# A new order of stages in the five engine calendars of a token, attention and quantized-output kernel

**Profiler page.** How to read it: one execution, slowest core, us unless ns; L and a number is a source line. 1 busy time by engine, 2 the same in 40 slices (tenths; PEclk the granted TensorE clock), 3 DMA queues, 4 the chain that set the end, 5 groups by cost and what they waited for, 6 DMA issues and landing times.

```text
span 255.1 us, 7709 instructions
## 1 busy us (share of the span) xinstructions
PE 225.4 (88%) x3226; PEld 165.5 (65%) x3226; DVE 208.3 (82%) x438; ACT 87.4 (34%) x181; POOL 187.9 (74%) x98
## 2 busy tenths in 40 slices
PE   5999977988998999999899999998969937888925
PEld 5989544765774776858567758585736725567914
DVE  1058792899968989989999998999999999994831
ACT  6405673005330401538512024576002045100270
POOL 5815059999999999970999999519999999700051
PEclk9999999999999999999999999999999995799985
DMA  5483246220347411006540041165301400110002
GB/s 165 121 264 84 72 151 190 76 71 15 78 136 170 162 44 42 4 6 176 140 141 0 5 130 37 43 167 132 122 0 45 147 20 3 41 44 3 0 1 82
DMA packets 19443, 21.24 MB, mean 83 GB/s; under 512 B 2417, under 2 KB 13905, under 8 KB 19409
## 3 DMA queue, kind: packets, MB, share of 16 engines
q1 hardware_dynamic: 18640, 18.65, 24.4%
q0 software_dynamic: 768, 2.11, 3.2%
HBM read 14.98 MB, written 5.77 MB: 81 GB/s over the span
## 4 chain that ended last, share of the span: by engine, by line
PE 60%; DVE 21%; issue 7%; DMA 5%; ACT 3%; POOL 3%; SPq 0%; DVEq 0%; ACTq 0%; POOLq 0%
PE scr L914 9%; PE y_ps L1048 8%; PE w_ps L1031 7%; DVE zz L832 6%; PE y_ps L994 5%; PE scr L904 5%; PE scr L967 5%; PE scr L891 4%; PE scr L928 4%; PE scr L868 3%; PE scr L943 3%; POOL uu L434 3%; DVE e_hg L803 2%; PE q_ps L994 2%; DMA k_sb<-k_far 2%
## 5 line engine op out<-in xcount | busy, mean ns | idle before, releaser
L434 POOL TENSOR_TENSOR uu<-vg,kk 128x1024 f32<-128x1024 f32 x64 | 150.8, 2390 | 25.0 <-DMA vg<-v_far 24.9
L832 DVE TENSOR_TENSOR zz<-e_hg,q_ps 128x1524 f32<-128x1524 f32 x32 | 55.3, 1729 | 0.0
L803 DVE TENSOR_TENSOR_SCAN e_hg<-decay,w_ps 128x512 f32<-128x512 f32 x32 | 39.0, 1218 | 6.8 <-PE w_ps L1031 5.9
L1031 PE MATMUL w_ps<-uu,comb 128*32 128x128 f32 x1024 | 36.3, 284 | 1.1 <-POOL uu L434 1.1
L1031 PEld LDWEIGHTS w_ps<-uu,comb 128*32 128x32 f32 x1024 | 28.4, 114 | 10.0 <-issue 7.5
L1048 PE MATMUL y_ps<-zz,coll 128*32 128x128 f32 x768 | 28.3, 281 | 5.7 <-DVE zz L832 5.7
L1048 PEld LDWEIGHTS y_ps<-zz,coll 128*32 128x32 f32 x768 | 19.6, 111 | 18.6 <-issue 8.8
L385 POOL DMA_INDIRECT tok_dom<-in_table,ids_sb x16 | 15.5, 966 | 13.4 <-DVE tok_dom L632 7.4
L393 POOL TENSOR_TENSOR tok_dom<-tok_dom,bf 128x1024 f32<-128x1024 f32 x4 | 8.7, 2185 | 21.3 <-ACT tmp_b L522 21.3
L818 DVE TENSOR_TENSOR zz<-e_hg,q_ps 128x512 f32<-128x512 f32 x32 | 21.8, 681 | 0.3 <-issue 0.3
L505 ACT ACTIVATE y_t<-y_ps 128x512 f32<-128x512 f32 x8 | 4.8, 596 | 39.4 <-PE y_ps L1048 39.1
(11 more groups left out here) (113 smaller groups left out, 360.8 us busy)
## 6 DMA issues: line engine op xcount, KB each, us to landing
vg<-v_far SPq DMA_DIRECT2D x32, 256.0 KB, 3.8
v_far<-v_sb SPq DMA_DIRECT2D x8, 256.0 KB, 2.4
out_h<-tok_dom SPq DMA_DIRECT2D x8, 256.0 KB, 2.2
k_far<-kk SPq DMA_DIRECT2D x12, 128.0 KB, 2.6
k_sb<-k_far SPq DMA_DIRECT2D x4, 384.0 KB, 5.2
wexp<-in_w_exp SPq DMA_DIRECT2D x1, 256.0 KB, 2.8
tok_dom<-in_table,ids_sb POOLq DMA_INDIRECT x16, 2.9
wproj<-in_w_proj SPq DMA_DIRECT2D x1, 256.0 KB, 2.8
```

What stands on the lines that cost most here:

```text
L434: pool.tensor_tensor(uu[:, g % NU, two], v_of.to_broadcast(shape), k_of.to_broadcast(shape), ALU.mult).then_inc(s_u, 1)
L803: dve.tensor_tensor_scan(states(g).rearrange("p a m -> p (a m)"), decay[:, NA * n:NA * (n + 1)].rearrange("p a m -> p (a m)"), w.rearrange ...
L832: dve.tensor_tensor(z, e.to_broadcast(shape), q.to_broadcast(shape), ALU.mult).then_inc(s_z, 1)
L1031: last = pe.matmul(w_ps[32 * hp:32 * hp + 32, g % NW, a], comb[:, NA * n + a, hp], uu[:, g % NU, hp, a], start=True, stop=True, skip_group ...
```

**Timings so far.**

| what | value |
|---|---|
| median of three runs | 257.23 us (256.53 to 257.84) |
| the profiled execution, its span | 256.91 us, 255.1 us |
| PE busy | 225.4 us (88%) |
| VectorE (DVE) busy | 208.3 us (82%) |
| GpSimd (POOL) busy | 187.9 us (74%) |
| ScalarE (ACT) busy | 87.4 us (34%) |
| VectorE busy in 40 to 60 us | 14.71 of 20 us |
| VectorE busy in 150 to 200 us | 47.81 of 50 us |
| granted TensorE clock in 10 to 20 us and in 210 to 220 us | 1.00 and 0.52 |

**Computes.**

```python
# B, S = 2, 1024; DIM 256; 8 domains x 32 expansions; 16 heads of 16 x 16; all float32
h = emb_table[x]                                  # token layer
# for tokens whose domain_map entry is d >= 0:
h = h + 0.1 * (h @ W_exp[d].T) @ W_proj[d].T
# attention layer, h = h + attn(layernorm(h)):
q, k, v = split(layernorm(h) @ Wqkv_w.T + Wqkv_b);  k = k * d ** -0.5
retention = 1 - sigmoid(Lambda_raw)
state = retention * state + Gamma * outer(v_t, k_t)   # step over t, for every head
y_t = (W_static + state) @ q_t
h = h + y @ out_w.T + out_b
# last layer: rows of layernorm(h) and of the weight are rounded to 127 levels
h = h + (round(xhat / xs) @ round(w / ws).T) * xs * ws + ffn_bias
```

**Change tried.** The text of the calendars is new; no stage is rewritten. The diff is cut to slot -1 and the first slots after it, where most is moved. At the start TensorE wakes 10 times and 8 more in the calendar, the wakes between base_t and xhat_t are gone, and expand 0.0 comes before dom. ScalarE scales the k bias (b_scale) ahead of dom 0.0, and the output bias rows (bo_hi, bo_mid, bo_lo) stand behind more of v, k and q. VectorE has w_comb between mask 0.0 and mask 0.1, and w_amax between stat1 0.0 and rstd1 0.0. SyncE writes and reads back k of chunk 0 at group 4 (before: 3 and 5). GpSimd gathers chunk 1 without first waiting for corr 0.1. Later slots are shifted by a few places, for instance scaled 0.1 from 56 to 53, fix 0.1 stays at 28 and fix 1.0 goes from 47 to 54.

```diff
-WAKE = 18
+WAKE = 10
...
 PE_CALENDAR = """
-    -1: base_t 0.0, base_t 0.1, wake 0.4, dom 0.0, expand 0.0, expand 0.1, corr 0.0, corr 0.1, wake 0.16, xhat_t 0.0,
-    wake 0.8, xhat_t 0.1, wake 0.3, v 0.0, k 0.0, q 0.0, v 0.1, k 0.1, base_t 1.0, q 0.1; 0: dom 1.0; 1: base_t 1.1,
...
+    -1: wake 0.8, base_t 0.0, base_t 0.1, expand 0.0, dom 0.0, expand 0.1, corr 0.0, corr 0.1, xhat_t 0.0, wake 0.10,
+    xhat_t 0.1, v 0.0, k 0.0, q 0.0, v 0.1, k 0.1, base_t 1.0, q 0.1; 0: dom 1.0; 2: base_t 1.1, expand 1.0, expand
...
 ACT_CALENDAR = """
-    -1: sigmoid 0.0, base_t 0.0, domain 0.0, base_t 0.1, dom 0.0, w_scale 0.0, sqrt1 0.0, xhat 0.0, sqrt1 0.1, xhat_t
-    0.0, xhat 0.1, xhat_t 0.1, bo_hi 0.0, w_round 0.0, v 0.0, bo_mid 0.0, b_scale 0.0, k 0.0, bo_lo 0.0, q 0.0, v 0.1,
...
+    -1: sigmoid 0.0, base_t 0.0, base_t 0.1, domain 0.0, b_scale 0.0, dom 0.0, w_scale 0.0, sqrt1 0.0, xhat 0.0, sqrt1
+    0.1, xhat_t 0.0, xhat 0.1, xhat_t 0.1, v 0.0, k 0.0, q 0.0, bo_hi 0.0, v 0.1, bo_mid 0.0, k 0.1, w_round 0.0,
...
 DVE_CALENDAR = """
-    -1: w_ret 0.0, mask 0.0, mask 0.1, stat1 0.0, rstd1 0.0, stat1 0.1, rstd1 0.1, w_amax 0.0, w_comb 0.0, bo_less
-    0.0, bo_less2 0.0, w_int 0.0, w_coll 0.0, w_lag 0.0; 1: mask 1.0, qk 0.0; 2: mask 1.1; 5: stat1 1.0, gv0 0.0, gv1
...
+    -1: w_ret 0.0, mask 0.0, w_comb 0.0, mask 0.1, stat1 0.0, w_amax 0.0, rstd1 0.0, stat1 0.1, rstd1 0.1, w_coll 0.0,
+    bo_less 0.0, w_lag 0.0, bo_less2 0.0, w_int 0.0; 1: mask 1.0, qk 0.0; 3: mask 1.1; 5: stat1 1.0, gv0 0.0, gv1 0.0;
...
 SP_CALENDAR = """
-    -1: copy_v 0.0; 2: copy_v 0.1; 3: copy_k 0.0; 5: read_k 0.0; 8: copy_v 1.0; 10: copy_k 1.0, copy_v 1.1; 11: read_k
...
+    -1: copy_v 0.0; 1: copy_v 0.1; 4: copy_k 0.0, read_k 0.0; 7: copy_v 1.0; 8: copy_k 1.0; 9: read_k 1.0; 12: copy_v
...
 POOL_CALENDAR = """
-    -1: gathers 0.1, gathers 0.0, decays 0.0, gathers 2.0, after 0.1, gathers 1.1, gathers 1.0; 24: gathers 2.1; 26:
...
+    -1: gathers 0.1, gathers 0.0, decays 0.0, gathers 2.0, gathers 1.0, gathers 1.1; 20: after 0.1; 24: gathers 3.0,
...
```

More of the change, by code:

```diff
@@ L59 @@
 PE_CALENDAR = """
-    -1: base_t 0.0, base_t 0.1, wake 0.4, dom 0.0, expand 0.0, expand 0.1, corr 0.0, corr 0.1, wake 0.16, xhat_t 0.0,
-    wake 0.8, xhat_t 0.1, wake 0.3, v 0.0, k 0.0, q 0.0, v 0.1, k 0.1, base_t 1.0, q 0.1; 0: dom 1.0; 1: base_t 1.1,
-    expand 1.0; 3: expand 1.1; 4: w_t 0.0; 6: corr 1.0, pair0 0.0, pair1 0.0; 8: corr 1.1; 10: w_row 0.0; 11: fix 0.0;
-    14: xhat_t 1.0; 15: xhat_t 1.1; 17: v 1.0, k 1.0; 18: w_t 0.1; 21: v 1.1; 23: k 1.1; 24: pair1 0.1; 27: pair0 0.1;
-    28: fix 0.1; 30: q 1.0; 31: base_t 2.0, base_t 2.1; 32: dom 2.0; 35: expand 2.0, expand 2.1; 37: pair0 1.0; 39:
@@ L65 @@
[L65 to L69, removed]
@@ L70 @@
-    2.1; 101: pair0 3.0; 104: q 3.1; 107: pair1 3.0, attn 2.0; 109: attn 2.1; 111: fix 3.0; 116: xq_t 2.0, ffn 2.0;
-    120: xq_t 2.1; 122: ffn 2.1; 123: pair0 3.1; 124: pair1 3.1; 128: fix 3.1; 130: wake 3.10; 139: attn 3.0, attn
-    3.1, wake 3.20, xq_t 3.0, ffn 3.0, xq_t 3.1, ffn 3.1, wake 3.6
+    -1: wake 0.8, base_t 0.0, base_t 0.1, expand 0.0, dom 0.0, expand 0.1, corr 0.0, corr 0.1, xhat_t 0.0, wake 0.10,
+    xhat_t 0.1, v 0.0, k 0.0, q 0.0, v 0.1, k 0.1, base_t 1.0, q 0.1; 0: dom 1.0; 2: base_t 1.1, expand 1.0, expand
@@ new lines @@
+    1.1, w_t 0.0; 6: corr 1.0, pair0 0.0; 7: pair1 0.0; 8: corr 1.1; 11: w_t 0.1, w_row 0.0; 12: fix 0.0; 15: xhat_t
+    1.0, xhat_t 1.1; 17: v 1.0, k 1.0; 19: v 1.1; 21: k 1.1; 24: pair1 0.1; 27: pair0 0.1; 28: q 1.0, fix 0.1; 31:
+    base_t 2.0, base_t 2.1; 35: dom 2.0, expand 2.0, expand 2.1; 38: pair0 1.0; 39: corr 2.0; 41: q 1.1; 42: corr 2.1,
+    pair1 1.0; 43: attn 0.0; 44: xhat_t 2.0, attn 0.1; 46: xhat_t 2.1; 47: v 2.0, v 2.1; 49: k 2.0; 51: k 2.1; 54: fix
+    1.0, xq_t 0.0, ffn 0.0; 56: xq_t 0.1, ffn 0.1; 58: q 2.0, pair0 1.1; 59: pair1 1.1; 62: fix 1.1; 63: base_t 3.0,
@@ new lines @@
+    base_t 3.1; 67: dom 3.0, expand 3.0, expand 3.1; 70: pair0 2.0; 71: corr 3.0; 72: q 2.1; 74: corr 3.1, pair1 2.0;
+    75: attn 1.0; 76: xhat_t 3.0, attn 1.1; 78: xhat_t 3.1; 79: v 3.0, v 3.1; 81: k 3.0; 83: k 3.1; 86: fix 2.0, xq_t
+    1.0, ffn 1.0; 88: xq_t 1.1, ffn 1.1; 90: q 3.0, pair0 2.1; 91: pair1 2.1; 94: fix 2.1; 102: pair0 3.0; 104: q 3.1;
+    106: pair1 3.0; 107: attn 2.0; 108: attn 2.1; 118: fix 3.0, xq_t 2.0, ffn 2.0; 120: xq_t 2.1, ffn 2.1; 122: pair0
+    3.1; 123: pair1 3.1; 126: fix 3.1; 127: wake 3.10; 139: attn 3.0, attn 3.1, wake 3.20, xq_t 3.0, ffn 3.0, xq_t
@@ L73 @@
+    3.1, ffn 3.1, wake 3.6
 """
 ACT_CALENDAR = """
-    -1: sigmoid 0.0, base_t 0.0, domain 0.0, base_t 0.1, dom 0.0, w_scale 0.0, sqrt1 0.0, xhat 0.0, sqrt1 0.1, xhat_t
-    0.0, xhat 0.1, xhat_t 0.1, bo_hi 0.0, w_round 0.0, v 0.0, bo_mid 0.0, b_scale 0.0, k 0.0, bo_lo 0.0, q 0.0, v 0.1,
-    k 0.1, domain 1.0, base_t 1.0, q 0.1; 4: dom 1.0; 6: base_t 1.1; 7: w_t 0.0; 8: sqrt1 1.1; 14: w_row 0.0; 15: xhat
-    1.0, xhat 1.1, xhat_t 1.0, xhat_t 1.1, v 1.0; 16: k 1.0, w_t 0.1; 23: v 1.1, y 0.0; 27: k 1.1; 30: q 1.0; 31:
@@ L79 @@
[L79 to L83, removed]
@@ L84 @@
-    y 2.0; 98: q 3.0; 104: y 2.1; 105: q 3.1; 108: sqrt2 2.1; 110: xhat2 2.0, xhat2 2.1; 112: quant 2.0; 115: xq_t
-    2.0, quant 2.1; 117: xq_t 2.1; 122: y 3.0; 139: y 3.1, sqrt2 3.0, xhat2 3.0, sqrt2 3.1, quant 3.0, xhat2 3.1, xq_t
-    3.0, quant 3.1, xq_t 3.1
+    -1: sigmoid 0.0, base_t 0.0, base_t 0.1, domain 0.0, b_scale 0.0, dom 0.0, w_scale 0.0, sqrt1 0.0, xhat 0.0, sqrt1
+    0.1, xhat_t 0.0, xhat 0.1, xhat_t 0.1, v 0.0, k 0.0, q 0.0, bo_hi 0.0, v 0.1, bo_mid 0.0, k 0.1, w_round 0.0,
@@ new lines @@
+    bo_lo 0.0, domain 1.0, q 0.1; 2: base_t 1.0; 4: dom 1.0; 5: base_t 1.1; 7: w_t 0.0; 8: sqrt1 1.1, w_t 0.1; 9: xhat
+    1.0, xhat 1.1, w_row 0.0; 10: xhat_t 1.0; 15: xhat_t 1.1, v 1.0; 16: k 1.0; 21: v 1.1; 24: k 1.1, y 0.0; 27: q
+    1.0; 31: base_t 2.1; 34: base_t 2.0; 38: domain 2.0, dom 2.0; 39: y 0.1; 43: q 1.1, sqrt1 2.1, xhat 2.0, xhat 2.1,
+    xhat_t 2.0; 44: xhat_t 2.1, sqrt2 0.1; 46: v 2.0; 47: xhat2 0.0, xhat2 0.1; 48: v 2.1, k 2.0; 51: quant 0.0; 52: k
+    2.1, xq_t 0.0; 53: quant 0.1; 55: y 1.0, xq_t 0.1; 62: q 2.0; 63: base_t 3.1; 66: base_t 3.0; 70: domain 3.0, dom
@@ L87 @@
+    3.0; 71: y 1.1; 74: q 2.1; 75: sqrt1 3.1, xhat 3.0, xhat 3.1, xhat_t 3.0; 76: xhat_t 3.1, sqrt2 1.1; 78: v 3.0;
+    79: xhat2 1.0, xhat2 1.1; 80: v 3.1, k 3.0; 83: quant 1.0; 84: k 3.1, xq_t 1.0; 85: quant 1.1; 87: y 2.0, xq_t
+    1.1; 94: q 3.0; 103: y 2.1; 106: q 3.1; 108: sqrt2 2.1; 111: xhat2 2.0, xhat2 2.1; 115: quant 2.0; 116: xq_t 2.0;
+    117: quant 2.1; 119: y 3.0, xq_t 2.1; 139: y 3.1, sqrt2 3.0, xhat2 3.0, sqrt2 3.1, quant 3.0, xhat2 3.1, xq_t 3.0,
+    quant 3.1, xq_t 3.1
 """
@@ L88 @@
 DVE_CALENDAR = """
-    -1: w_ret 0.0, mask 0.0, mask 0.1, stat1 0.0, rstd1 0.0, stat1 0.1, rstd1 0.1, w_amax 0.0, w_comb 0.0, bo_less
-    0.0, bo_less2 0.0, w_int 0.0, w_coll 0.0, w_lag 0.0; 1: mask 1.0, qk 0.0; 2: mask 1.1; 5: stat1 1.0, gv0 0.0, gv1
-    0.0; 7: stat1 1.1; 8: rstd1 1.1; 11: qk 0.1; 26: gv0 0.1, gv1 0.1; 31: qk 1.0; 33: mask 2.0; 35: mask 2.1; 36: gv0
-    1.0; 38: stat1 2.0; 39: stat1 2.1; 41: rstd1 2.1, gv1 1.0; 42: stat2 0.0; 43: stat2 0.1; 44: rstd2 0.1; 45: amax
-    0.0; 46: amax 0.1; 50: qk 1.1; 52: scaled 0.0; 56: scaled 0.1; 58: gv0 1.1; 60: gv1 1.1; 63: qk 2.0; 65: mask 3.0;
@@ new lines @@
+    bo_less 0.0, w_lag 0.0, bo_less2 0.0, w_int 0.0; 1: mask 1.0, qk 0.0; 3: mask 1.1; 5: stat1 1.0, gv0 0.0, gv1 0.0;
+    7: stat1 1.1; 8: rstd1 1.1; 11: qk 0.1; 26: gv0 0.1, gv1 0.1; 31: qk 1.0; 33: mask 2.0; 35: mask 2.1, gv0 1.0; 39:
+    stat1 2.0; 40: stat1 2.1; 41: rstd1 2.1, gv1 1.0; 42: stat2 0.0; 43: stat2 0.1; 44: rstd2 0.1; 45: amax 0.0; 50:
+    amax 0.1; 52: qk 1.1, scaled 0.0; 53: scaled 0.1; 56: gv0 1.1; 57: gv1 1.1; 63: qk 2.0; 65: mask 3.0; 67: mask
+    3.1, gv0 2.0; 71: stat1 3.0; 72: stat1 3.1; 73: rstd1 3.1, gv1 2.0; 74: stat2 1.0; 75: stat2 1.1; 76: rstd2 1.1;
@@ L99 @@
+    77: amax 1.0; 82: amax 1.1; 84: qk 2.1, scaled 1.0; 85: scaled 1.1; 88: gv0 2.1; 89: gv1 2.1; 95: qk 3.0; 99: gv0
+    3.0; 105: gv1 3.0; 106: stat2 2.0; 107: stat2 2.1; 108: rstd2 2.1; 109: amax 2.0; 114: amax 2.1; 116: qk 3.1,
+    scaled 2.0; 117: scaled 2.1; 120: gv0 3.1; 121: gv1 3.1; 133: stat2 3.0, rstd2 3.0; 135: stat2 3.1, amax 3.0,
+    rstd2 3.1; 137: amax 3.1; 138: scaled 3.0, scaled 3.1
 """
 SP_CALENDAR = """
-    -1: copy_v 0.0; 2: copy_v 0.1; 3: copy_k 0.0; 5: read_k 0.0; 8: copy_v 1.0; 10: copy_k 1.0, copy_v 1.1; 11: read_k
@@ L102 @@
-    1.0; 15: copy_v 2.0, copy_v 2.1; 18: copy_k 2.0; 20: read_k 2.0; 21: store 0.0, store 0.1; 23: copy_v 3.0, copy_v
-    3.1; 26: copy_k 3.0; 28: read_k 3.0; 29: store 1.0, store 1.1; 32: store 2.0, store 2.1, store 3.0, store 3.1
+    -1: copy_v 0.0; 1: copy_v 0.1; 4: copy_k 0.0, read_k 0.0; 7: copy_v 1.0; 8: copy_k 1.0; 9: read_k 1.0; 12: copy_v
+    1.1; 15: copy_v 2.0; 18: copy_v 2.1; 19: copy_k 2.0, read_k 2.0, store 0.0; 21: store 0.1; 23: copy_v 3.0; 26:
```

(7 more changed lines are left out.)

**Predicted.** The prediction took the body to be filled almost to the brim by TensorE and VectorE, so a start delay carries to the end unless gaps absorb it. Sum: 257.2 + 7.8 - 2.5 + 1 = 263.5 us, range 259 to 267.5 us.

**Effect.** The kernel now needs 4.5% more time.

The changed kernel takes 268.81 us (median of 10; 267.95 to 271.85) against 257.54 us for the kernel before in the same comparison (median of 10). The ratio is 1.0448, 95% interval 1.0403 to 1.0493: 11.3 us slower, above the predicted range. The profiled execution took 268.56 us with a span of 266.8 us, which was 255.1 us before.

A forecast was written before the change was run, and what follows sets the result against it.

The forecast's parts named there:

- That step: On VectorE, w_comb between the masks waits for weight transfers until about 17.7 us; the second mask starts 7.8 us later.
- What follows from the mask: Behind the second mask nothing gets shorter: first v product at about 33.7 us, first uu product at about 42.5 us.
- the way from the mask to v 0.0: Chain over corr, stat1, rstd1, xhat and xhat_t; v 0.0 stays 10.7 us behind the second mask, nothing in between shorter.
- the dropped wakes: At the start, fewer wakes and the earlier expand together save under 1 us, ahead of a wait.
- the earlier expand: At the start, expand moved forward, together with the dropped wakes, saves under 1 us ahead of a wait.
- what is given back later: After the start, the earlier read of k and the reordered body win back time; 2.5 us subtracted in the sum.
- the earlier read of k: read_k one group earlier; the read takes 4.7 us of the chain, and its earlier issue gives back 1 to 2 us.
- the new order of the later slots: The reordered body of the kernel gives back another 0 to 1 us.
- the clock: TensorE, idle while VectorE waits, may run its first products at its lower level, which could cost 1 to 2 us.
- The way to the other side: From 40 us on, the reordered body closes over 8 us of VectorE and TensorE gaps: about 255.5 us; chance of faster 0.08.

**Why the prediction was wrong in its size and right in its direction.**

**The main cause is a late start.** The first v product (v 0.0) starts at 33.95 us instead of 25.94 us, and the second scan stands 7.7 us late. With the start of every calendar put back and only the later slots new, the kernel took 261.74 us, 7.1 us less than the changed kernel's 268.81. The stage w_comb (VectorE's work on the weight comb) between the two masks is enough for such a start: moved alone in the kernel before, it made the kernel 8.7 us slower (265.92 against 257.24 us), with the second mask at 23.37 us instead of 15.29 us. The prediction said that this stage would wait for its transfers until 17.7 us and move the mask by 7.8 us; it waited until 18.28 us and moved the mask by 8.3 us. That step held.

**What follows from the mask held in part by luck.** v 0.0 was predicted at 33.7 us and the first uu product at 42.5 us, and they came at 33.95 and 42.57 us. But the prediction took the way from the mask to v 0.0 as unchanged. With w_comb alone moved, v 0.0 came at 35.14 us, since eight corr matmuls took 3.68 us at the lower clock (0.62 from 20 to 29 us) instead of 1.89, and the old wakes stood between them and the transpose of xhat; the changed kernel is 1.2 us earlier, where those wakes are gone and ten others stand further back. The prediction gave the dropped wakes under 1 us, ahead of a wait.

**w_comb is not the only delay of the start.** The prediction took the earlier expand for a small saving and did not count the earlier scaling of the k bias at all. With w_comb put back in the changed kernel, v 0.0 was still at 34.35 us. Scaling the k bias ahead of dom, together with expand ahead of dom, cost 4.7 us when moved alone (261.84 against 257.17 us). With w_comb and the k bias put back, the stage w_amax waited for a transfer until 22.74 us and ten wakes at the lower clock (4.47 us) held the transpose of xhat, and v 0.0 stood at 32.90 us. The delays run side by side, so they don't add: undoing one uncovers the next.

**The step that failed is what is given back later.** The prediction subtracted 2.5 us for it: 1 to 2 us for the earlier read of k and up to 1 us for the new order of the later slots (the middles of these make 2.0 us; the clock went in at its lower end, 1 us). The first is worth nothing. The read follows its own writes and waits for them; behind the old start it was issued at 42.48 us where it was 41.71 us before, and the second scan did not move (0.04 us). The second has the wrong sign: the new later slots behind the old start took 261.74 us against 257.24 us, 4.5 us more. With three of the moved stages (xq_t, ffn and scaled) put back it was 260.70 us, 1.0 us less, within the spread of the runs. What makes up the 4.5 us stays open; the trace shows VectorE, busy for 56.35 of 58 us behind scan 20 before, with 1.8 us more work and 3.2 us more idle time there. In the kernels with w_comb alone and with k bias and expand alone moved, which have a late start and the old later slots, the delay of the second scan (7.6 and 3.5 us) was the same to 0.1 us twenty scans on.

**The sum.** The two parts add up. The second scan of the changed kernel is 7.7 us late, and the new later slots behind the old start make the last scan 5.2 us late; the last scan of the changed kernel is 12.8 us late. In both kernels with new later slots the part behind the last scan is 1.1 to 1.2 us shorter (28.5 us, 29.7 us before), and 7.7 + 5.2 - 1.2 is the 11.7 us by which the span grew. The steps inside are not all alike: between scans 26 and 27 the changed kernel loses 1.5 us, and 0.2 us with w_comb put back and the clock at 1.00 instead of 0.84 (195 to 205 us). The prediction's 1 to 2 us for the clock fit this size, but not this place: it meant the first products. There the clock was 0.69 from 16 to 20 us and 0.76 from 20 to 29 us, mostly beside the chain of waits that ended last.

**The way to the other side** was that the new later slots would close over 8 us of gaps. They gained at times (scan 12 was 1.3 us early behind the old start) and had lost it again by scan 21.

**What to carry to other kernels.**

An in-order engine makes each stage a gate for all behind it: before a stage that waits for a transfer is moved forward, compare the time at which its transfer lands with the time at which the next stage could run. Where the following stretch has no slack, such a delay reaches the end in full (7.6 us at the second scan and at the 23rd, with w_comb alone moved), so count nothing as given back unless a row shows an idle gap, or a collision of two engines, that the later start avoids. When a whole schedule is new, undo the changes in groups (start, later slots), since delays side by side make single undos look weak: putting w_comb back in the changed kernel gave 2.6 us, and moving it alone in the kernel before cost 8.7 us.

**What the runs showed of the hardware.**

VectorE instructions of one shape took very different times, depending on what GpSimd did. The changed kernel's w_int fell into the time after 42.57 us, when GpSimd was multiplying uu without a pause:

```profile
43.33 1.92 DVE L687 TENSOR_TENSOR bo<-bo,bo_part 128x256 f32<-128x256 f32 x1 [0.58 <-ACT bo_part L557]
...
45.52 4.35 DVE L698 TENSOR_SCALAR ws_diag<-idf,ws 128x128 f32<-128x128 f32 x2 [0.26 <-ACT wf L566]
...
49.78 2.59 DVE L699 TENSOR_SCALAR wf<-wf 128x512 f32<-128x512 f32 x1
```

Before, with GpSimd idle around 32 us, the same took 0.43, 0.48 and 0.42 us. The three lines alone are 7.5 us longer. One instruction of w_lag went the other way, 2.46 us beside uu before and 0.42 us ahead of uu now. Together this explains why VectorE's busy time rose by 5.2 us without more work. It moved the first scan to 9.9 us late, where the first uu product was 7.9 us late. The chain of the changed kernel that ended last goes through these instructions to the first scan:

```profile
47.47 2.23 DVE ws_diag L698
49.78 2.59 DVE wf L699
52.37 1.13 DVE e_hg L803
```

The second scan follows 3.67 us behind the first, with VectorE never idle between. So part of its 7.7 us can be due to this collision, though 7.6 us stood there too in the kernel with w_comb alone moved, where the same instructions took 0.42 to 0.48 us. No run takes the two apart; w_round, for which w_int waits, stands later in ScalarE's new order. The Trainium skill, SBUF — State Buffer, section "Who interferes with whom", says that a DVE instruction with two SBUF inputs contends with a GpSimd instruction that reads SBUF, that one in a 2-port mode contends with GpSimd too, and that the later one blocks for the whole instruction. The trace agrees for two inputs: bo, with both in SBUF, took 1.92 us, and one uu product took 2.37 us (mean). It agrees in the other order as well: before, the first uu product took 3.93 us beside w_coll's instructions of two inputs, and the median of all was 2.36 us.
